# Forward stage of a spectral network: transposes first in a step, and the first pixels asked for in the stage before

## The diff under test

In `fwd` on TensorE the blocks for T2 and X move ahead of F1 and F2, so that a step is T1, T2, X, F1, F2, each with the waits it had. In `inv_loads` the queue issues the loads of the first six quarters of the next layer's forward stage in the two steps `t == 8, u == 0, q < 2`, three in each, after the stores of the first two pairs have landed; `fwd_loads` then issues only the quarters from the seventh on.

```diff
--- before.py
+++ after.py
@@ -341,6 +341,12 @@
                         if a.pair >= 2:
                             sp.wait_ge(S["pY"], l * 128 + (a.pair - 2) * 8 + q // 2 * 4 + 4)
                         load_pixels(l, first, a)
+                    if t == PAIRS // 2 and u == 0 and q < 2 and l + 1 < layers:
+
+                        for v in range(2):
+                            sp.wait_ge(yst[v], (l * 16 + 2) * 32)
+                        for s in range(3 * q, 3 * q + 3):
+                            load_quarter(s)
                 over_steps(sp, step)
                 for u in range(2):
                     sp.wait_ge(yst[u], (l + 1) * 16 * 32)
@@ -352,7 +358,7 @@
                     if s >= FR:
 
                         sp.wait_ge(S["pT1"], (l - 1) * 128 + 2 * (s - FR) + 2)
-                    load_quarter(s)
+                        load_quarter(s)
                     if s % 6 == 3 and s // 6 < W_EARLY // 2:
                         w = s // 6 * 2
                         sp.dma_start(weight_rows(w), wmix[l, w:w + 2].rearrange("w p n -> p w n")).then_inc(S["w_loaded"], 16)
@@ -523,6 +529,27 @@
                                 o = h * 512 + i * 128
                                 last = tr(P[h][:, i * 128:i * 128 + 128], zq[a.s % FR][:, o:o + 128])
                             last.then_inc(S["pT1"], 1)
+                    a = At(t, u, q, 8)
+                    if a.ok:
+
+                        wait(pe, "eF1", b64 + a.pair * 4 + 4)
+                        wait(pe, "eT2", b64 + a.s)
+                        for i in range(4):
+                            o = (a.q * 4 + i) * 128
+                            last = tr(P[4][:, i * 128:i * 128 + 128], Ax[a.par][:, o:o + 128])
+                        last.then_inc(S["pT2"], 1)
+                    a = At(t, u, q, 14)
+                    if a.ok and a.q < 2:
+
+                        wait(pe, "eF2", b32 + a.pair * 2 + 2)
+                        if a.q == 0:
+                            wait(pe, "eXa", b16 + a.pair)
+                        else:
+                            wait(pe, "eXd", b16 + a.pair + 1)
+                        for i in range(4):
+                            k = a.q * 4 + i
+                            last = tr(P[7][:, i * 128:i * 128 + 128], Xy[:, k * 128:k * 128 + 128])
+                        last.then_inc(S["pX"], 1)
                     a = At(t, u, q, 3)
                     if a.ok:
 
@@ -541,15 +568,6 @@
                                     out = P[2 + r][g * 32:g * 32 + 32, o:o + 256].rearrange("p (i h c) -> p i h c", h=2, c=16)
                                 last = nc.tensor.matmul(out, f1s[rows, :], src, start=True, stop=True)
                         last.then_inc(S["pF1"], 1)
-                    a = At(t, u, q, 8)
-                    if a.ok:
-
-                        wait(pe, "eF1", b64 + a.pair * 4 + 4)
-                        wait(pe, "eT2", b64 + a.s)
-                        for i in range(4):
-                            o = (a.q * 4 + i) * 128
-                            last = tr(P[4][:, i * 128:i * 128 + 128], Ax[a.par][:, o:o + 128])
-                        last.then_inc(S["pT2"], 1)
                     a = At(t, u, q, 9)
                     if a.ok and a.q % 2 == 1:
 
@@ -564,18 +582,6 @@
                                     last = nc.tensor.matmul(P[5 + c][j * 32:j * 32 + 32, o * 256:o * 256 + 256].rearrange("p (b k) -> p b k", k=8),
                                                             f2s[rows, r * 64 + j // 2 * 32:r * 64 + j // 2 * 32 + 32], v[rows, r, :, x:x + 8], start=r == 0, stop=r == 1)
                         last.then_inc(S["pF2"], 1)
-                    a = At(t, u, q, 14)
-                    if a.ok and a.q < 2:
-
-                        wait(pe, "eF2", b32 + a.pair * 2 + 2)
-                        if a.q == 0:
-                            wait(pe, "eXa", b16 + a.pair)
-                        else:
-                            wait(pe, "eXd", b16 + a.pair + 1)
-                        for i in range(4):
-                            k = a.q * 4 + i
-                            last = tr(P[7][:, i * 128:i * 128 + 128], Xy[:, k * 128:k * 128 + 128])
-                        last.then_inc(S["pX"], 1)
                 over_steps(pe, step, PAIRS // 2 + 2)
             mix(0)
             inv(0, True)
```

## What the kernel has to compute

```python
for l in range(LAYERS):                      # LAYERS = 4
    xf = jnp.fft.rfft2(h)                    # forward stage: only 32 x 16 modes are kept
    top = jnp.einsum('bixy,ioxy->boxy', xf[:, :, :M1, :M2], w1)      # mix stage
    bot = jnp.einsum('bixy,ioxy->boxy', xf[:, :, -M1:, :M2], w2)
    of = jnp.zeros(xf.shape, dtype=xf.dtype)
    of = of.at[:, :, :M1, :M2].set(top)
    of = of.at[:, :, -M1:, :M2].set(bot)
    sc = jnp.fft.irfft2(of, s=(64, 64))      # inverse stage
    y = sc + jnp.einsum('bihw,oi->bohw', h, pw_w[l]) + pw_b[l][None, :, None, None]
    y = (y - mean(y)) * jax.lax.rsqrt(var(y) + EPS)   # per channel, over images and pixels
    h = jax.nn.gelu(y * gamma + beta, approximate=False)
```

## Baseline

| | before |
|---|---|
| median of 3 runs | 2792.32 us (2785.29 to 2792.57) |
| profiled execution, its own time | 2789.79 us |
| its span in the profile | 2788.0 us |
| mean granted TensorE clock | 0.925 |
| TensorE busy | 2315.3 us (83%) |
| VectorE busy | 1711.1 us (61%) |
| ScalarE busy | 1753.7 us (63%) |
| 16 DMA engines, share of the span | 57% on the main queue, 193 GB/s |

### Its profile

How to read it: one execution, slowest core, us unless ns; L and a number is a source line. 1 busy time by engine, 2 the same in 40 slices (tenths; PEclk the granted TensorE clock), 3 DMA queues, 4 the chain that set the end, 5 groups by cost and what they waited for, 6 DMA issues and landing times. The chain is left out here.

```text
span 2788.0 us, 75068 instructions
## 1 busy us (share of the span) xinstructions
PE 2315.3 (83%) x32251; PEld 1463.7 (53%) x32251; DVE 1711.1 (61%) x2617; ACT 1753.7 (63%) x2739; POOL 192.5 (7%) x237
## 2 busy tenths in 40 slices
PE   7569979965997997599979956996996577765999
PEld 4546646654664665566646655663221466633444
DVE  4657767765776776567767755775002877744443
ACT  2823357766776776767767775775996477722333
POOL 0000000000000000000000000000000233301443
PEclk9879989988999999899989988998998799976999
DMA  4645567646998873699977457997552000012342
GB/s 167 198 143 214 213 260 241 213 145 207 361 349 293 283 239 108 190 341 350 351 273 237 158 175 244 362 356 279 194 178 65 1 1 1 1 26 50 89 92 58
DMA packets 179062, 537.18 MB, mean 193 GB/s; under 512 B 23183, under 2 KB 38223, under 8 KB 178511
## 3 DMA queue, kind: packets, MB, share of 16 engines
q1 hardware_dynamic: 178735, 532.38, 57.0%
HBM read 362.57 MB, written 170.37 MB: 191 GB/s over the span
## 5 line engine op out<-in xcount | busy, mean ns | idle before, releaser
L395 PE MATMUL P<-cst,mem 128*128 128x128 f32 (+1 forms) x3760 | 560.4, 286 | 75.2 <-ACT mem L658 26.3
L395 PEld LDWEIGHTS P<-cst,mem 128*128 128x128 f32 (+1 forms) x3760 | 408.3, 143 | 245.7 <-issue 191.3
L640 ACT ACTIVATE mem<-P,small 128x512 f32<-128x512 f32 x512 | 323.6, 684 | 331.5 <-PE P L502 245.4
L502 PEld LDWEIGHTS P<-cst,mem 64*128 64x128 f32 x4096 | 249.1, 187 | 207.9 <-DVE mem L778 110.9
L790 DVE BATCH_NORM_STATS2 mem<-mem 128x6 f32<-128x512 f32 x512 | 327.2, 681 | 35.4 <-ACT mem L640 35.2
L502 PE MATMUL P<-cst,mem 64*128 64x128 f32 x4096 | 298.5, 285 | 0.0
L820 DVE COPY mem<-P 128x512 f32<-128x512 f32 x384 | 246.8, 683 | 78.8 <-PE P L395 77.5
L630 ACT ACTIVATE mem<-mem,small 128x1024 f32<-128x1024 f32 x192 | 238.0, 1240 | 42.2 <-DMA mem<-z_d 42.2
L449 PE MATMUL P<-mem 128*64 128x64 f32 x4096 | 161.4, 252 | 114.5 <-issue 53.8
L778 DVE COPY mem<-P 128x512 f32<-128x512 f32 x256 | 176.6, 690 | 106.5 <-PE P L395 106.0
L783 DVE COPY mem<-P 128x512 f32<-128x512 f32 x256 | 174.8, 686 | 108.7 <-PE P L483 108.7
(11 more groups left out here) (168 smaller groups left out, 3162.1 us busy)
## 6 DMA issues: line engine op xcount, KB each, us to landing
mem<-z_d SPq DMA_DIRECT2D x384, 512.0 KB, 4.9
z_d<-mem SPq DMA_DIRECT2D x256, 512.0 KB, 6.5
mem<-in_wmix SPq DMA_DIRECT2D x64, 1024.0 KB, 8.6
G_d<-mem SPq DMA_DIRECT2D x128, 256.0 KB, 3.5
mem<-G_d SPq DMA_DIRECT2D x128, 256.0 KB, 5.7
hz<-z_d SPq DMA_DIRECT2D x64, 512.0 KB, 4.6
mdB<-dT_d SPq DMA_DIRECT2D x44, 384.0 KB, 5.6
mem<-in_x SPq DMA_DIRECT2D x128, 12.0 KB
```

Source lines behind the costliest of these rows:

```text
L395: return nc.tensor.matmul(out, in_, ident[0:n, 0:n], start=True, stop=True, is_transpose=True)
L502: last = nc.tensor.matmul(banks[x][:, j * 128:j * 128 + 128], ATs[o, a.q % 2, j * 128:j * 128 + 128], i2c[o, x * 128:x * 128 + 128], start ...
L640: nc.scalar.activation(ychunk(a, h), P[4 + 2 * (a.q % 2) + h][:, :], ACT.Identity, bias=bias0 if first else pwb_c).then_inc(S["eY"], 1)
```

## A guess before measuring

TensorE, with work in 138.85 of 140 us, was taken to bound the forward stage. From 2792.3 us, 30 us for fewer turns and 15 us for early loads gave 2747; the prediction was 2746 us, range 2724 to 2774.

## Measured

Change in run time: -1.5%.

| | before | after |
|---|---|---|
| median of 4 runs | 2788.81 us | 2746.52 us (2742.59 to 2748.64) |
| profiled execution, its own time | 2789.79 us | 2748.64 us |
| its span | 2788.0 us | 2746.9 us |
| mean granted TensorE clock | 0.925 | 0.92 |

The ratio of after to before is 0.9848, with a 95% interval of 0.9832 to 0.9864: 42 us less. A run of before was added beside those of after, which is why its median differs a little from the table ahead.

What follows compares the result with a forecast made beforehand.

Steps and rivals of the forecast that it cites:

- fewer turns: Forward stages, TensorE: 8 groups a pair instead of 12, at 0.155 us each, save 0.62 us a pair, 30 us in all.
- early loads: Start of the three forward stages: pixels already there save 4.2 us and 1 us more each, 15 us in all.
- Few new waits: Forward step: VectorE and ScalarE stay below the new 11.2 us a pair, and transposes' values were made a step earlier or more.
- 9.7 and 9.8 us a pair: Forward stage: time VectorE and ScalarE need for a pair of images, both below TensorE's new 11.2 us.
- The first part: Forward stage start: with the pixels there already, about 4.2 us of the idle before the Gelu table load go.
- Another 1 us a stage: Forward stages: later loads no longer queue, which saves another 1 us in each of three.
- the last stores of the inverse stage should lose little: End of inverse stage: DMA queues are thinning out when the early loads are issued, so the last stores lose little.
- The strongest way to the other side: Forward steps: TensorE stops for VectorE's copies, late transforms delay ScalarE; 100 us lost, 2850 us; slower by over 0.3% had 0.07.

## Looking back

### Why the prediction came out, and which of its steps missed

The time forecast for the changed kernel was 2746 us, in a range of 2724 to 2774, and it took 2746.5. The forecast added 30 us for fewer turns and 15 us for early loads, 45 us in all. Measured were 42, all from the order and nothing from the loads, so two errors in opposite directions nearly cancelled. It is also luck that the time fits to 1 us: the forecast started from 2792.3 us, the median of three runs of the kernel before, and with a fourth run that median is 2788.8.

**Main cause.** TensorE bounded the forward stage, and the new order of its instructions gives all of the gain: with the order changed alone, and the loads where they were, the kernel took 2746.7 us against 2788.6 before. T1, T2 and X are transposes, F1 and F2 transforms. The order saves in two ways: TensorE turns less often between the two kinds (0.62 us a pair of images), and it no longer waits behind VectorE's copy of X (0.44 us a pair).

**Fewer turns between transposes and transforms: right, with the size forecast.** The forecast took 0.155 us for each group of like matmuls beside its matmuls, four groups fewer a pair of images, 30 us in all. After the change a group of 48 transforms takes 1.46 us and one of 16 transposes 1.90, just what that price gives; in the middle of the stage 0.62 of the 1.0 us saved a pair are turns. A kernel with T1 and F1 cut into halves that alternate, so with eight more turns a pair, took 2911.5 us, 123 more than before, but that is no clean price: of 2.33 us more a pair, 1.58 belong to the cut of F1 across column groups. The Trainium skill, "TensorEngine Tiling (Array Packing)", section "Key Properties", says that changing the tiling mode drains TensorE. By that rule every passage between the 128-row transposes and the 64-row, 32-column transforms costs, and none between F1 and F2 does. The trace agrees: weight loads idle 0.41 and 0.17 us at each such passage, and the 0.17 before F2 went once F1 stood ahead of it.

**"Few new waits": right in the main, but the step left out a wait that went away.** Before, X was transposed after the transforms, VectorE's 1.73 us copy of X then held up its copy of T1, and TensorE's next T1 stood for about 0.44 us a pair until its bank was free. Moving X ahead of F2 alone, with as many turns as before, took 2769.6 us, 19 less than before. Moving T2 alone, with X left behind, saved the turns but made this wait 0.6 us, and took 2773.9 us, 15 less instead of the 30 that turns alone would give. Both moves together save 42. In the middle of the stages a pair took 11.87 us before, 11.52 with X moved alone, 11.47 with T2 moved alone and 10.81 with both. Turns and wait together come to 0.62 + 0.44 = 1.06 us a pair, 51 us over 48 pairs. 42 arrive: that pace is of the middle of the stage, while over the first stage as a whole, from the first copy of F1 to the last, 175.7 us became 163.8, 0.77 us a pair. "Few new waits" missed a little here too: in the changed kernel TensorE now and then stops for 1 to 1.6 us with nothing to wait for in the profile, some 6 us over the three stages, where the middle of the stages before had no such stop. Why is not shown. The forecast's 9.7 and 9.8 us a pair for VectorE and ScalarE are a little high, as 110.00 and 108.99 us for 11.84 pairs are 9.3 and 9.2, but that both stay below TensorE's new pace holds.

**Early loads worth 15 us: wrong, they are worth about nothing where they stand.** The first part held: from the statistics to the Gelu table load the kernel got 4.2 us shorter at each of three starts. Another 1 us a stage, for later loads that no longer queue, did not show: with the early loads alone the three forward stages took 205.1, 207.4 and 207.5 us against 205.6, 206.3 and 205.2. What failed most is the step that "the last stores of the inverse stage should lose little" because the DMA queues thin out. The loads were issued while the DMA engines were still busy, in one queue with the last stores: with the early loads alone their share at the end of layer 1's inverse stage went from 0.73 to 1.00, and TensorE, busy without a break for 17.4 us before, needed 20.5 us for the same work. Two stores issued behind three of these loads took 9.1 us to land instead of 6.7, and ScalarE's next copy, which needs their buffer, stood for 3.2 us. In the changed kernel this end became 4.7 and 4.0 us longer in two layers. With the early loads alone the kernel took 2786.4 us against 2788.6 (ratio 0.9993, 0.9977 to 1.0008). Issued behind the last stores instead, the same loads left the inverse stage as it was and gave 2780.3 us.

**The strongest way to the other side,** that TensorE would stop at each transpose for VectorE's copies and lose 100 us, didn't happen. VectorE had 110 us of work in 140 before, and the new order gives its copies the whole time of the transforms; after, sixteen transposes in a row take the 1.90 us of an unhindered group, and the pair takes 10.81 us.

### What to carry to other kernels

On an engine that is busy all the time, take the price of a passage between two kinds of matmul from start to start in groups of several sizes, and gather like work into one group per step. Then ask of each group which copy it triggers and what that copy delays: a gap inside a group's weight loads shows a wait that the engine's busy time hides. A load moved earlier is only free if the stretch it moves into has room on the DMA engines and no store or load that the engines need stands behind it; the place just behind the last store gave more than the place ahead of it.

### What the runs showed of the hardware that was not expected

Half of F1 takes nearly as long as all of it. Four matmuls (8 records) on two of the four column groups took 0.57 us start to start, eight (16 records) on all four 0.59, so cutting a transform across column groups saves no time and costs the second half in full.

A group of transposes and a group of transforms cost the same beside their matmuls, within what the rows resolve: 4, 8, 12 and 16 transposes take 0.59, 1.02, 1.46 and 1.90 us, and 16, 32 and 48 records of transform matmuls 0.59, 1.03 and 1.46 us. Both lines have 0.15 to 0.16 us left at a size of nothing, at full granted clock.

In one place a short stop was followed by a lower clock. With the order changed alone, TensorE's weight loads stood for 3.77 us in the first forward stage, until 514.79. The granted clock was 1.00 from 507 to 511 us, 0.86 from 511 to 514.8 and 0.54 from 515 to 521, near the lower level of 1.2 GHz, and the sixteen transposes started at 514.79 took 3.60 us instead of 1.90. The stop of 1.62 us in the changed kernel left the clock at 1.00.
